# Linear attention and a composed FFN on one core: loads of factor pairs spread over the attention's tiles, the softmax of their weights between the opening steps, projection weights and x first in the queue

**Profile.** The page is one execution under the profiler, slowest core; times in us unless marked ns, Lnnn a source line. Parts: engine busy times, 40 slices in busy tenths (PEclk is TensorE's granted clock), DMA queues, the critical chain, the costliest instruction groups (busy, mean ns, idle before and its releaser), DMA issues.

```text
span 919.9 us, 35195 instructions
## 1 busy us (share of the span) xinstructions
PE 869.9 (95%) x14144; PEld 746.7 (81%) x14144; DVE 679.2 (74%) x1520; ACT 560.0 (61%) x1294; POOL 340.6 (37%) x408
## 2 busy tenths in 40 slices
PE   3799999999998999999799999999999999999996
PEld 2688888888887888888677997888888888888885
DVE  5688888888887888787566656777777777777764
ACT  3688888888887888787655553444444444444441
POOL 3477777777777777766240000000000000000000
PEclk9899999999999999999999999999999999999998
DMA  5422222222221222211289842222222222222221
GB/s 174 107 67 63 70 61 67 60 68 61 68 72 56 60 68 64 64 56 27 72 217 229 220 101 70 69 68 68 68 68 68 68 68 70 69 69 70 70 53 34
DMA packets 110951, 74.14 MB, mean 81 GB/s; under 512 B 71012, under 2 KB 104420, under 8 KB 110820
## 3 DMA queue, kind: packets, MB, share of 16 engines
q1 hardware_dynamic: 110820, 72.24, 29.6%
HBM read 39.18 MB, written 8.39 MB: 52 GB/s over the span
## 4 chain that ended last, share of the span: by engine, by line
issue 56%; PE 19%; ACT 10%; POOL 10%; DMA 2%; SPq 1%; DVE 1%; POOLq 0%; ACTq 0%; DVEq 0%
PE psum L890 8%; POOL scratch L353 5%; PE psum L967 3%; ACT v_pairs L444 3%; POOL qT L373 3%; POOL w_hl L364 2%; ACT scratch L459 2%; PE psum L945 2%; ACT qT_heads L489 2%; ACT qT_heads L490 2%; PE psum L932 2%; PE psum L989 2%; PE psum L979 1%; PE psum L939 1%; ACT v_parts L432 1%
## 5 line engine op out<-in xcount | busy, mean ns | idle before, releaser
L890 PE MATMUL psum<-wqkv_hl,w_hl 128*128 128x512 f32 (+1 forms) x1536 | 348.5, 375 | 12.9 <-DVE wqkv_hl L621 9.1
L890 PEld LDWEIGHTS psum<-wqkv_hl,w_hl 128*128 128x128 f32 x1536 | 264.1, 191 | 61.1 <-issue 11.5
L1147 PE MATMUL psum<-w_hl,split_store 128*128 128x512 f32 x512 | 181.7, 399 | 0.0
L415 POOL TENSOR_TENSOR rstd<-var,exponent 128x4 f32<-128x4 f32 x16 | 16.1, 1008 | 428.5 <-DVE var L692 428.5
L588 ACT ACTIVATE split_store<-psum 128x512 fp32r<-128x512 f32 x128 | 76.8, 600 | 140.8 <-PE psum L890 140.7
L1149 PE MATMUL psum<-w_hl,split_store 128*128 128x256 f32 x512 | 143.8, 281 | 0.0
L855 DVE TENSOR_TENSOR split_store<-scratch,split_store 128x512 fp32r<-128x512 f32 x128 | 85.8, 685 | 46.1 <-ACT scratch L592 46.0
L1147 PEld LDWEIGHTS psum<-w_hl,split_store 128*128 128x128 f32 x512 | 96.3, 188 | 24.0
L703 DVE TENSOR_TENSOR scores_sb<-psum,const_sb 128x1024 f32<-128x1024 f32 x64 | 78.3, 1224 | 31.8 <-PE psum L967 31.8
L1080 PE MATMUL psum<-split_store 128*128 128x256 f32 (+1 forms) x576 | 92.9, 322 | 5.3 <-DVE split_store L738 5.3
L1149 PEld LDWEIGHTS psum<-w_hl,split_store 128*128 128x128 f32 x512 | 96.8, 189 | 0.8
(11 more groups left out here) (100 smaller groups left out, 1463.4 us busy)
## 6 DMA issues: line engine op xcount, KB each, us to landing
slot<-factors SPq DMA_DIRECT2D x64, 320.0 KB, 4.3
xT_in<-xT SPq DMA_DIRECT2D x64, 128.0 KB, 2.9
stream<-x SPq DMA_DIRECT2D x64, 128.0 KB, 2.9
v_parts<-v_parts SPq DMA_DIRECT2D x128, 64.0 KB, 2.0
scratch<-stream SPq DMA_DIRECT2D x16, 512.0 KB, 3.0
out<-stream SPq DMA_DIRECT2D x16, 512.0 KB, 2.9
v_parts<-feat SPq DMA_DIRECT2D x240, 32.0 KB, 1.9
slot<-w_qkv SPq DMA_DIRECT2D x2, 384.0 KB, 3.9
```

The lines of the kernel that those rows point to most:

```text
L890: product = mm(to, left[a], right[b], start=start and first and i == 0, stop=(last and i == 2) or not start, skip_group_check=not start)
L1147: mm(to.rearrange("p (a n) -> p a n", a=2), high, w2_hl[:, :, f, :], start=(f == 0), stop=True, skip_group_check=True)
```

**Timings so far.**

| what | value |
| --- | --- |
| time, median of 3 (lowest, highest) | 923.8 us (923.46, 930.28) |
| profiled execution: time, span | 921.68 us, 919.9 us |
| granted TensorE clock, mean over the span | 0.991 |
| busy, share of the span | PE 95%, PEld 81%, DVE 74%, ACT 61%, POOL 37% |
| factor loads on the queue (`slot<-factors`) | x64, 320 KB each, 4.3 us to landing |
| swaps of v (`v_parts<-v_parts`) | x128, 64 KB each, 2.0 us to landing |
| x and its transpose | x64 each, 128 KB each, 2.9 us to landing |

**Task.**

```python
def attn(x, w_qkv, w_out):                 # causal linear attention, all fp32
    q, k, v = split(x @ w_qkv)             # (8, 1024, 16, 16) each
    q, k = elu(rope(q) * S) + 1, elu(rope(k) * S) + 1
    # scan over the tokens
    kv = kv + k_t v_t^T ; ks = ks + k_t
    out_t = (q_t kv) / max(q_t . ks, 1e-6)
    return out @ w_out
...
def compose(logits, A, B):                 # 64 pairs of factors, rank 64
    vals, idx = top_k(logits, 32); w = softmax(vals)
    return einsum('k,kir,kro->io', w, A[idx], B[idx])
...
x = layernorm(x + attn(x, w_qkv, w_out))
W1, W2 = compose(logits1, A1, B1), compose(logits2, A2, B2)   # 256x1024, 1024x256
x = layernorm(x + gelu(x @ W1) @ W2)
```

**Change tried.** It does four things. SyncE loads both blocks of `w_qkv` and the transposed x of tiles 0 and 1 first, then the rope table, the triangles and the constants, then the residual rows of these tiles; `w_out` comes behind the loads of tile 2. The eight gathers of the first four slots are no longer issued in one go ahead of tile 4's loads, but two at a time at the end of steps 4, 10, 16 and 22. ScalarE copies `w_out` and makes the exponentials of the top logits after step -2; VectorE subtracts for the low part of `w_out` after step -1, makes the softmax weights after step 0 and copies their broadcast after step 1. TensorE broadcasts the weights after step 1, into bank b_y, from the copied triangles, and waits for the copy and for `w_out` at step 2.

```diff
--- before.py
+++ after.py
@@ -24,6 +24,8 @@
 ROUNDS = PAIRS // SLOTS
 GROUP = 4
 GROUPS = TILES // GROUP
+
+FIRST_FACTORS = (4, 10, 16, 22)
 FB = FFN // P
 RING = 4
 SPLITS = 2
@@ -242,21 +244,26 @@
         def _(sp):
             tokens = x.rearrange("(t p) d -> t p d", p=P)
 
+            def load_x(t, p):
+                sp.dma_start(xT_in[:, p, :], xT[t]).then_inc(s_xin[p], 16)
+
+            def load_residual(t, p):
+                sp.dma_start(stream[:, t, :], tokens[t]).then_inc(s_res[p], 16)
+
             def load_tile(t, p):
-                sp.dma_start(xT_in[:, p, :], xT[t]).then_inc(s_xin[p], 16)
-                sp.dma_start(stream[:, t, :], tokens[t])\
-                    .then_inc(s_res[p], 16)
+                load_x(t, p)
+                load_residual(t, p)
 
             sp.dma_start(logit_sb[:], logits).then_inc(s_logits, 16)
             qkv_rows = w_qkv.rearrange("(k p) n -> p k n", p=P)
             for k in range(KT):
                 sp.dma_start(raw_qkv[:, k * 3 * DIM:(k + 1) * 3 * DIM], qkv_rows[:, k, :]).then_inc(s_wqkv[k], 16)
-                load_tile(k, k)
+                load_x(k, k)
+            sp.dma_start(rope_tab[:], rope_table).then_inc(s_rope, 16)
+            sp.dma_start(tri_raw, tri).then_inc(s_tri, 16)
             sp.dma_start(const_sb[:], consts).then_inc(s_const, 16)
-            sp.dma_start(tri_raw, tri).then_inc(s_tri, 16)
-            sp.dma_start(rope_tab[:], rope_table).then_inc(s_rope, 16)
-            sp.dma_start(raw_out.rearrange("p (k n) -> p k n", k=KT), w_out.rearrange("(k p) n -> p k n", p=P))\
-                .then_inc(s_wout, 16)
+            for k in range(KT):
+                load_residual(k, k)
 
             def gather(fc, n, s, first):
 
@@ -285,14 +292,17 @@
                     swap_v(t, t % 2)
                 if has(t, 6):
                     next_tile(t + 6, t % 2)
+                if t in FIRST_FACTORS:
+                    if t == FIRST_FACTORS[0]:
+                        sp.wait_ge(topk_done, 1)
+                        sp.wait_ge(w_low, KT + 1)
+                    s = FIRST_FACTORS.index(t)
+                    gather(0, s, s, True)
 
             next_tile(2, 0)
+            sp.dma_start(raw_out.rearrange("p (k n) -> p k n", k=KT), w_out.rearrange("(k p) n -> p k n", p=P))\
+                .then_inc(s_wout, 16)
             next_tile(3, 1)
-
-            sp.wait_ge(topk_done, 1)
-            sp.wait_ge(w_low, KT + 1)
-            for s in range(SLOTS):
-                gather(0, s, s, True)
 
             tile_steps(step, first=-2, last=TILES - 1)
             with sp.Fori(1, ROUNDS) as r:
@@ -516,17 +526,11 @@
             for k in range(KT):
                 act.wait_ge(s_wqkv[k], 16)
                 copy(wqkv_hl[:, 0, k, :], raw_qkv[:, k * 3 * DIM:(k + 1) * 3 * DIM], ACT.Copy).then_inc(w_high, 1)
-            act.wait_ge(s_wout, 16)
-            copy(wout_hl[:, 0].rearrange("p k n -> p (k n)"), raw_out, ACT.Copy).then_inc(w_high, 1)
-
-            act.wait_ge(s_const, 16)
-
-            act.wait_ge(topk_done, 1)
-            nc.scalar.activation(top_exp[:], top_val[:], ACT.Exp, bias=neg_max[:, 0:1],
-                                 accum_out=top_sum[:]).then_inc(top_exp_done, 1)
             act.wait_ge(s_tri, 16)
             copy(tri_r, tri_raw.rearrange("p (a n) -> p a n", a=2), ACT.Copy)
+            act.wait_ge(s_const, 16)
             act.wait_ge(zeroed, 3)
+
             def split_factors(fc, n, s):
                 act.wait_ge(s_slot[s], 32 * (fc * ROUNDS + n + 1))
                 pair = fc * PAIRS + n * SLOTS + s
@@ -538,7 +542,13 @@
                 for part in LARGE_HALVES:
                     copy(factor_hl[:, 0, s % SPLITS, part], slot[:, s, part], ACT.Copy).then_inc(factor_high, 1)
 
-            tile_steps(step, last=LAST - 1)
+            tile_steps(step, last=-2)
+            act.wait_ge(s_wout, 16)
+            copy(wout_hl[:, 0].rearrange("p k n -> p (k n)"), raw_out, ACT.Copy).then_inc(w_high, 1)
+            act.wait_ge(topk_done, 1)
+            nc.scalar.activation(top_exp[:], top_val[:], ACT.Exp, bias=neg_max[:, 0:1],
+                                 accum_out=top_sum[:]).then_inc(top_exp_done, 1)
+            tile_steps(step, first=-1, last=LAST - 1)
             act.wait_ge(factor_w_ready, 1)
             split_factors(0, 0, 0)
             step(LAST)
@@ -764,11 +774,12 @@
                     split_factors(0, 0, 1)
 
             nc.vector.memset(b_acc, 0.0).then_inc(acc_zeroed, 1)
-            step(-3)
+            tile_steps(step, last=-1)
 
             dve.wait_ge(w_high, KT + 1)
             nc.vector.tensor_tensor(wout_hl[:, 1].rearrange("p k n -> p (k n)"), raw_out,
                                     wout_hl[:, 0].rearrange("p k n -> p (k n)").bitcast(F32), ALU.subtract).then_inc(w_low, 1)
+            step(0)
 
             dve.wait_ge(top_exp_done, 1)
             chained(nc.vector.reciprocal(top_inv[:], top_sum[:]))
@@ -776,11 +787,11 @@
             for fc in range(2):
                 last = nc.vector.tensor_scalar(top_w[:, fc, :], top_scaled[:], const("ident")[0:2, fc:fc + 1], None, ALU.mult)
             last.then_inc(top_w_done, 1)
+            step(1)
+
             dve.wait_ge(bcast_ready, 1)
-            nc.vector.tensor_copy(factor_w[:], b_o[:, 0:2 * PAIRS].rearrange("p (f n) -> p f n", f=2))\
-                .then_inc(factor_w_ready, 1)
-            tile_steps(step, first=-2)
-
+            nc.vector.tensor_copy(factor_w[:], b_y[:, 0:2 * PAIRS].rearrange("p (f n) -> p f n", f=2)).then_inc(factor_w_ready, 1)
+            tile_steps(step, first=2)
 
             def normalise1(g):
                 for j in range(GROUP):
@@ -1007,6 +1018,8 @@
 
                         pe.wait_ge(scores_masked, t)
                     pe.wait_ge(qnorm_ready, t + 1)
+                    if t == 0:
+                        pe.wait_ge(s_const, 16)
                     transpose(b_qT, q_norm[:, parity, :]).then_inc(qT_psum, 1)
                     project_v(t, t % XRING)
                     transpose_k(t, t % KRING)
@@ -1014,6 +1027,10 @@
                     if t > LAST:
 
                         pe.wait_ge(scores_masked, TILES)
+                    if t == 2:
+
+                        pe.wait_ge(factor_w_ready, 1)
+                        pe.wait_ge(w_low, KT + 1)
                     output_projection(t - 2)
                 if has(t, -1):
 
@@ -1051,18 +1068,18 @@
             pe.wait_ge(w_low, KT)
             step(-3)
 
-            pe.wait_ge(s_const, 16)
-            pe.wait_ge(s_tri, 16)
-            pe.wait_ge(top_w_done, 1)
-            for fc in range(2):
-                for half in range(2):
-                    last = mm(b_o[half * RANK:(half + 1) * RANK, fc * PAIRS:(fc + 1) * PAIRS],
-                              tri_raw[0:2, RANK:2 * RANK], top_w[:, fc, half:TOPK:2], start=True, stop=True)
-            last.then_inc(bcast_ready, 1)
-
-            pe.wait_ge(factor_w_ready, 1)
-            pe.wait_ge(w_low, KT + 1)
             pe.wait_ge(acc_zeroed, 1)
+
+            def broadcast_weights():
+
+                pe.wait_ge(top_w_done, 1)
+                ones = tri_r[0:2, 0, RANK:2 * RANK].bitcast(F32)
+                for fc in range(2):
+                    for half in range(2):
+                        last = mm(b_y[half * RANK:(half + 1) * RANK, fc * PAIRS:(fc + 1) * PAIRS], ones,
+                                  top_w[:, fc, half:TOPK:2], start=True, stop=True)
+                last.then_inc(bcast_ready, 1)
+
             def add_pair(fc, n, s, first):
 
                 pe.wait_ge(factor_low, fc * PAIRS + n * SLOTS + s + 1)
@@ -1081,7 +1098,9 @@
                                   skip_group_check=True)
                 last.then_inc(pair_summed, 1)
 
-            tile_steps(step, first=-2, last=LAST)
+            tile_steps(step, first=-2, last=1)
+            broadcast_weights()
+            tile_steps(step, first=2, last=LAST)
 
             pe.wait_ge(qk_used, TILES)
             pe.wait_ge(y_used, LAST - 1)
```

**Effect.** The edit hardly moved the run time (+0.43%).

| | before | after |
| --- | --- | --- |
| median (lowest to highest), 20 runs each | 926.46 us (922.9 to 930.45) | 931.2 us (926.04 to 934.82) |
| ratio, 95% interval | | 1.0043 (1.0025 to 1.0061) |
| profiled execution: time, span | 921.68, 919.9 us | 926.53, 924.7 us |

The executions of one kernel spread over 8 us, so one trace beside another shows where time can go, and the sizes need the medians. Both profiled executions happen to lie 4.7 to 4.8 us under their medians.

The account below looks back on a forecast made before the run. Chains of waits, with no engine full, set the first 45 us; then a steady period per tile. Of about 6 us gained some 3.5 stay: 923.8 - 3.5 = 920.3 us, 80% range 916.5 to 923.8.

Parts of the forecast that it names:

- 6 us won in the opening: First 45 us: two waits removed and projection weights loaded earlier; 3.5, some 2 and about 0.5 us, together about 6 us.
- some 2.5 given back by the softmax: Opening steps: softmax work and low output weights now stand in the chain; of 6 us some 3.5 stay.
- the two terms named for that: VectorE's softmax between steps 0 and 1, about 2 us; low output weights, broadcast and copy before step 2, about 1 us.
- the gathers among the tiles at nothing: Four later gather pairs: each may delay a swap or x load by part of a microsecond; no term in the sum.
- the later gathers use a queue with room: SyncE's queue among the tiles: has room, since in 300 us ScalarE waited only once, 0.2 us, for a swap of v.
- 3.5 us at tile 1: Tile 1's projection on TensorE: without the wait for the factor-weight copy, its chain moves up by some 3.5 us.
- 6 us by the time the features of tile 2 are through: Opening: tile 4 loaded early gives ScalarE's tile 2 features some 2 us beyond 3.5; earlier projection weights about 0.5.
- 3.5 us after the softmax: Opening after steps 0 to 2: some 3.5 of the 6 us stay and reach the end.
- The rival that was named: Each gather pair blocks the queue about 2.4 us, delaying a needed swap; four times 1 to 1.5 us; no separate chance.

**Why the prediction was wrong.**

The prediction was 920.3 us from 923.8, a gain of 3.5 us: 6 us won in the opening, some 2.5 given back by the softmax (the two terms named for that, 2 and 1 us, add up to 3), and the gathers among the tiles at nothing. Measured was a loss of some 4 us (ratio 1.0043, 1.0025 to 1.0061).

**The main cause: the factor loads, moved among the attention's tiles, cost there more than the opening wins.** With the change in full, but the four pairs of gathers cut from 320 KB to 4 KB a load, the kernel took 0.9965 of the time before (0.9944 to 0.9987); with the bytes it took 1.0043, and 1.003 when measured again. The difference, 0.65 to 0.78% or 6 to 7 us, is what their traffic costs. Each ratio is against the kernel before on the same chip, but they are not all from one chip; on the chip of the 4 KB loads, the change with its full loads issued at these steps and once more later took 1.0019 (0.9995 to 1.0042). The gathers moved alone, with the opening's order and the softmax as before, brought no gain there either (1.002, 0.9995 to 1.0044), although tile 4 then came 1.7 us earlier.

**The step that failed: "the later gathers use a queue with room".** It asked whether SyncE's queue and the swaps of v had slack, and they nearly had: from 100 to 400 us ScalarE waited once, 0.2 us, for a swap, in the trace of before and in the first trace of the change alike. It did not ask who else uses the DMA engines, and so the sum has no term for the gathers. The attention is written out tile by tile, and while it runs the page's instruction queue (q8: 100 packets, 1.64 MB, 16.4 KB each) brings a packet every 4 to 5 us. The packet that matters for the scores at two places of the program was timed against a fixed point, the start of GpSimd's sum of the rotated q and k of tiles 14 and 20. In four traces without a pair of large gathers (a burst) just before those places (the kernel before, and the change with 4 KB gathers, with all gathers in one go ahead of tile 4, or with the gathers from step 28 on) it began 2.78 to 3.13 and 2.42 to 2.47 us ahead of that point; in the four with bursts (the change twice, the gathers moved alone, the gathers issued twice) 1.63 to 1.94, and 2.12 or less (once 0.38 us behind it). In the first four TensorE ran through the scores; in the other four it stopped at the very same two matmuls, for 0.90 us each time at the first and for 0.42 to 2.48 at the second, with no semaphore to wait for.

The Trainium skill (Advanced Engine Details and Errata, ISA Cache) gives a code cache line as 16 KB or 256 instructions; the packets' 16.4 KB agree, and the count is close. The Trainium skill (DMA: Bandwidth & Descriptors, Queues, rings and completion order) also says that each DMA engine takes its queues in turn, a packet at a time; the delayed packets under a burst agree in kind, though no run here shows the turns themselves. That the late packet is what TensorE stands for is likewise argued from these times: no run moved the code alone, and the first stop was 0.90 us in all four traces while its packet's start varied by 0.31 us.

**The clock makes a stop dearer.** In the kernel with the gathers moved alone, the stop of 2.48 us was followed by granted clocks of 0.50 and 0.53 in the next two stretches, the lower of the two levels (1.2 of 2.4 GHz); a projection took 2.76 us instead of 1.56, and the one burst cost 5.4 us. In the second trace of the change a stop of 2.49 us was followed by 0.58, and three bursts cost 5 us more than before. At that last place TensorE stops without a burst too, for 1.00 to 1.56 us in four traces, and in the one with 4 KB gathers the stop of 1.56 us was followed by a clock of 0.67; there a burst makes longer a stop that comes anyway (1.12 to 2.49 us). Which stop is followed by the lower clock is not the same in every execution: a stop of 1.49 us at 355 us in the first trace of the change was, one of 1.53 us at 381 us in before was not. Over tiles 13 to 27 the four traces with bursts took 96.32 us on average, from 93.57 to 101.26, and the four without 92.48, from 91.89 to 94.21.

The second trace of the change, TensorE behind the burst of step 22, and its clock (the last three columns are PEclk, DMA share, GB/s):

```profile
187.45 0.36 PE L978 MATMUL psum<-qT_heads,kT 32*64 32x64 f32 x12 [2.49 <-issue]
...
188.59 2.76 PE L901 MATMUL psum<-wqkv_hl,w_hl 128*128 128x512 f32 x6
```

```profile
184.00:188.00 4.00, 1.51 (x85) 1.26 (x81) 0.99 (x4) 2.32 (x6) 3.94 (x5) 1.00 0.62 168
188.00:192.00 4.00, 4.00 (x17) 3.31 (x17) 3.83 (x7) 1.14 (x3) 0.00 (x0) 0.58 0.02 5
```

**The opening came out near the forecast, but not in every execution.** Forecast were 3.5 us at tile 1, 6 us by the time the features of tile 2 are through, and 3.5 us after the softmax; by the start of GpSimd's sums the first trace of the change shows 3.48 at tile 1, 5.22 at tile 3 and 2.81 at tile 5. The softmax between steps 0 and 1 held TensorE for 1.71 us. The change with the gathers cut to 4 KB gained 0.35%, about 3.2 us, over the whole kernel. In a second execution of the change the clock was granted at 0.52 between 31.2 and 38 us, where it had been 0.75 in the first, and only 0.6 us were left at tile 5:

```profile
31.20:38.00 6.80, 5.84 (x24) 4.91 (x28) 4.93 (x10) 3.25 (x7) 1.42 (x3) 0.52 0.13 36
```

**The rival that was named** had each pair of gathers hold up a swap of v, four times 1 to 1.5 us, to near 925 us. Its size was close, 3.8 us for three bursts; its mechanism was not the one. In the first trace of the change no swap came late behind a burst; in the second one did, behind the gathers of step 22, and ScalarE waited 0.97 us for it, but TensorE used what ScalarE made of it only at 193.93 us, 4.9 us after it was ready. (Behind one burst ScalarE waited 0.35 us with the gathers moved alone, and 0.71 us with them issued twice.) ScalarE in the second trace of the change:

```profile
188.19 0.84 ACT L454 ACTIVATE v_pairs<-v_parts 64x256 f32<-64x256 f32 x2 [0.97 <-DMA v_parts<-v_parts]
```

**What stays open.** With the same loads at steps 28, 34, 40 and 46 the kernel took 0.9996 of the time before (0.9967 to 1.0025), between the change with 4 KB gathers and the change itself; with the loads at both sets of steps it took 1.0019 (0.9995 to 1.0042), no more than the change with its four. So the cost is not simply a sum over bursts, and it may hang on where the code fetch falls in the tile; the runs do not settle it. Three bursts account for 3.8 of the 6 to 7 us in the traces, with ranges that overlap; the rest is not assigned to a place. In the first trace of the change the largest single loss, 3.09 us between tiles 52 and 53, lies behind a stop far from every gather. The parts of the change also hang together: with the eight gathers put back in front of tile 4, and the rest of the change kept, the kernel took 1.0118 of the time before, because the gathers wait for the low part of the output weights, which the change makes later.

**What to carry to other kernels.**

Before a large load is moved into a "quiet" stage, ask what else uses the DMA engines there: in a kernel that is written out over hundreds of microseconds that seems to include the code itself, and a late fetch can stop the engine that bounds the stage. The DMA share before, 0.23 from 100 to 200 us, did not show this. Look in the waits for an engine idle for "issue" in the middle of a run of equal instructions, and at the granted clock behind it. When executions of one kernel spread by more than the effect, make the suspect smaller with everything else kept, compare medians, and use several traces to see at which places a stop always comes and at which it never does.

**What the runs showed of the hardware that was not expected.**

At two places of the attention a 16.4 KB instruction packet began 0.3 to 1.5 us later (2.8 us once) where a pair of 320 KB loads ran beside it, and TensorE stopped for 0.4 to 2.5 us in the dense small matmuls behind it. One packet came for every 248 to 252 of TensorE's matmuls and weight loads. The stop cost more than its length where the granted clock fell to 0.5 behind it: 2.48 us of stop became 5.4 us of delay. Without any such loads beside it such stops exist as well, 10.0 us of them at the scores' matmuls over the whole span of the kernel before, several of them at the same places in every trace.
